# Four-layer cross-attention kernel: a 16-head layer walked in groups of four heads, with its scores and values in three rounded passes

## Chip, cores and metric

One Trainium2 chip, one of its cores. The metric is the device time of one execution in microseconds, the median of several runs. Engines are called by the profile's names: PE is TensorE's products, PEld its weight loads, DVE is VectorE, ACT ScalarE, POOL GpSimd, SP SyncE, which issues most transfers.

## What is computed

x has 4 batches of 256 tokens with 256 features, the context 4 batches of 64 tokens. Four layers follow one another; all work in float32. Layer 0 and layer 1 are cross-attentions with 16 and 32 heads, then comes layer 2, which is a third and a fourth attention of the same form and an MLP, then layer 3 (16 heads of 16, and an MLP). The change is in layer 2's two attentions:

```python
def _cross_attention(q_in, kv_in, wq, bq, wk, bk, wv, bv, wo, bo, bias_k, bias_v):
    qh = (q_in @ wq + bq).reshape(b, q_len, H, K)          # H = 16 heads, K = 128
    kh = (kv_in @ wk + bk).reshape(b, t, H, K)
    vh = (kv_in @ wv + bv).reshape(b, t, H, K)
    kh = jnp.concatenate([kh, broadcast(bias_k)], axis=1)  # one more key for all
    vh = jnp.concatenate([vh, broadcast(bias_v)], axis=1)
    logits = jnp.einsum('bqhk,bthk->bhqt', qh, kh) / sqrt(K)
    weights = softmax(logits)
    ctx = jnp.einsum('bhqt,bthk->bqhk', weights, vh).reshape(b, q_len, H * K)
    return ctx @ wo + bo

h = layer_norm(x, ln1); x = x + _cross_attention(h, context, weights 1)
h = layer_norm(x, ln2); x = x + _cross_attention(h, context, weights 2)
h = layer_norm(x, ln_mlp); x = x + gelu(h @ w_fc1 + b_fc1) @ w_fc2 + b_fc2
```

## The kernel before

Everything stays on the core. The program is written per engine by hand, and each engine runs its list in order; semaphores tie them together. PSUM is three "wide" buffers of 1024 columns and two "narrow" ones of 512, handed out by `Ring`: `take_wide` and `take_narrow` give the buffer used longest ago among those named, and the product waits until it is drained.

Layer 2's queries are never formed. For each head n, `head_products2` makes keys and values of the context, in three passes on float32r operands: weights and context are each split in a high part (rounded to float32r) and a low part (the rest), and high x high, low x high and high x low are added in PSUM (`PARTS`). ScalarE makes the high part of the weights (`weights_high`), VectorE the low part (`kv_low`). ScalarE adds the bias on the way out (`head2`). Then the key product G = wq^T k (L860) and, for each pair of heads, the value product VW = v wo (L873) are formed with full float32 products, each of which is two records in the profile. wq has been multiplied by the norm's scale on POOL (`multiply_wq`), with a shift from `query_shift` on VectorE and `shift_wq` on ScalarE.

`precompute2(a)` does this for all 16 heads of attention a, `attend2(a)` then runs the attention: for each of the 8 blocks q of 128 tokens, the scores of 16 heads x 64 keys (`scores2`, L890, 4 full products of 512 columns), softmax, transposes of the probabilities (`turn_probs`, L570) and the values (L912, 8 full products of 256 columns). The order is precompute2(0), attend2(0), precompute2(1), attend2(1), mlp(1). The softmax: VectorE takes the maxima from PSUM (`front2`, L1498) and shifts half of the heads; ScalarE makes the exponentials (`exp2`, L1250, L1254); VectorE sums and takes the reciprocal (`middle`); POOL multiplies (`normalize`, L1792); ScalarE copies the transposed probabilities (`probs_turned`, L1111). VectorE adds the result to x, takes its statistics (`stat`, L1407) and, after POOL's rstd (L1768), normalizes it (`norm`, L1420).

At the layer's ends: layer 1's normalized x gets gamma and beta on POOL (L1918, L1919, the "affine" pair) after layer 1's last step. Before the MLP's first half can run to its end, VectorE spreads layer 3's values in eight copies (L1728), which wait for a clear on POOL (L1932); the `up` groups (L518) need the input's parts (`x_parts`, L1452, L1454), the `down` products (L537) the split hidden values (L1468, L1469). `up(0, 0)` begins with three idle products (L470).

## Time and profile before

| | us |
|---|---|
| median of 3 runs | 744.71 |
| lowest and highest | 742.63, 745.23 |
| profiled execution | 744.77 |
| its span | 743.0 |
| PE, PEld busy | 676.0, 480.8 |
| DVE, ACT, POOL busy | 487.4, 362.9, 311.9 |

The span is what the profiler recorded from first to last instruction; 1.77 us of the execution's time lie around it. Busy times of one engine are unions of its records. By code, layer 0 takes 0 to 219 us, layer 1 to 310.6, layer 2's attentions to 567.2 (precompute to 374.2, attend to 437.6, precompute to 500.6, attend to the end), its MLP to 626, layer 3 the rest.

### The profile page before, as it was taken

How to read it: one execution, taken by the hardware profiler on the slowest of the kernel's cores; microseconds unless marked ns; L12 is line 12 of the kernel's file. 1: busy time of each engine (PE TensorE's matmuls, PEld its weight loads, DVE VectorE, ACT ScalarE, POOL GpSimd, SP SyncE). 2: the span in 40 equal slices, each digit the busy share in tenths (PEclk: the TensorE clock that was granted, in tenths of full speed). 3: DMA queues.
4: the chain of work that ended last, by engine and by line, in shares of the span. 5: the costliest groups of instructions: out<-in, count | busy, mean ns of one | idle time of the engine just before them, and what ended most of it. 6: DMA issues, size and time to landing. Idle time of an engine off the chain costs nothing.

```text
span 743.0 us, 11768 instructions
## 1 busy us (share of the span) xinstructions
PE 676.0 (91%) x4312; PEld 480.8 (65%) x4312; DVE 487.4 (66%) x848; ACT 362.9 (49%) x963; POOL 311.9 (42%) x306
## 2 busy tenths in 40 slices
PE   8789999898998887699999999999998999987898
PEld 7555556466983554567746877764776897455698
DVE  4356568757359999856555774436587774698544
ACT  2144444437344777555656535746651422585311
POOL 5034264534017999375135556004356223483100
PEclk9788999999999999999999999999999999998999
DMA  7955675000015000072420002230000003000000
GB/s 201 252 157 159 152 208 139 2 30 1 1 50 178 1 0 3 0 228 86 143 84 1 2 1 85 86 115 0 1 0 1 1 2 113 1 1 1 0 29 30
DMA packets 41010, 47.24 MB, mean 64 GB/s; under 512 B 5793, under 2 KB 35066, under 8 KB 40954
## 3 DMA queue, kind: packets, MB, share of 16 engines
q1 hardware_dynamic: 39784, 45.47, 20.9%
q10 hardware_dynamic: 1170, 1.02, 0.6%
q8 instruction: 35, 0.57, 0.3%
q14 instruction: 21, 0.17, 0.1%
HBM read 38.24 MB, written 8.13 MB: 62 GB/s over the span
## 4 chain that ended last, share of the span: by engine, by line
PE 62%; DVE 24%; ACT 5%; issue 3%; POOL 3%; DMA 2%; ACTq 0%; SPq 0%; DVEq 0%; POOLq 0%
PE narrow_ps L537 9%; PE wide_ps L518 8%; PE wide_ps L890 7%; PE narrow_ps L912 6%; PE wide_ps L832 5%; PE narrow_ps L720 5%; PE wide_ps L873 4%; DVE mx L1488 3%; DVE scoresb L1484 3%; PE wide_ps L570 3%; PE wide_ps L860 3%; DVE sums L1508 2%; PE wide_ps L656 2%; DVE mx L1570 2%; DVE region L1643 2%
## 5 line engine op out<-in xcount | busy, mean ns | idle before, releaser
L1768 POOL TENSOR_TENSOR rstd<-veps,mhalf 128x1 f32<-128x1 f32 x56 | 33.2, 594 | 163.4 <-DVE veps L1412 157.2
L1792 POOL TENSOR_TENSOR probs<-scoresb,rcp 128x1024 f32<-128x1024 f32 x36 | 70.2, 1950 | 26.9 <-DVE rcp L1513 26.8
L1111 ACT ACTIVATE probsT<-wide_ps 128x1024 f32<-128x1024 f32 x40 | 41.1, 1027 | 63.5 <-PE wide_ps L570 63.4
L537 PE MATMUL narrow_ps<-wstream_r,hidden 128*128 128x256 f32 x576 | 70.9, 284 | 0.3 <-DVE xB L1440 0.3
L537 PEld LDWEIGHTS narrow_ps<-wstream_r,hidden 128*128 128x128 f32 x576 | 70.4, 191 | 1.1 <-DVE xB L1440 0.5
L518 PE MATMUL wide_ps<-xq_r,wstream_r 128*128 128x512 f32 x192 | 63.7, 415 | 3.2 <-DVE xq_r L1452 3.2
L1570 DVE TENSOR_REDUCE mx<-wide_ps 128x2 f32<-128x640 f32 x64 | 49.5, 817 | 22.5 <-PE wide_ps L656 22.4
L570 PEld LDWEIGHTS wide_ps<-ident,probs 128*128 128x128 f32 x320 | 36.5, 143 | 42.3 <-issue 39.7
L570 PE MATMUL wide_ps<-ident,probs 128*128 128x128 f32 x320 | 43.1, 278 | 20.6 <-POOL probs L1792 16.3
L832 PE MATMUL wide_ps<-scoresb_r,probs_r 128*128 128x256 f32 x256 | 54.2, 295 | 6.5 <-DVE wstream_r L1624 4.2
L890 PE MATMUL wide_ps<-region,actT 128*128 128x512 f32 x128 | 57.3, 595 | 1.4 <-ACT scoresb L1250 1.4
L912 PE MATMUL narrow_ps<-region,probsT 128*128 128x256 f32 x256 | 57.7, 379 | 0.0
L1168 ACT ACTIVATE scoresb<-wide_ps,col 128x512 f32<-128x512 f32 x48 | 30.4, 685 | 55.0 <-PE wide_ps L518 54.7
L1764 POOL TENSOR_TENSOR xB<-xB,rows 128x256 f32<-128x256 f32 x40 | 30.3, 765 | 54.4 <-DVE rows L1695 53.8
L832 PEld LDWEIGHTS wide_ps<-scoresb_r,probs_r 128*128 128x128 f32 x256 | 41.6, 189 | 17.1 <-issue 10.5
L912 PEld LDWEIGHTS narrow_ps<-region,probsT 128*128 128x128 f32 x256 | 47.5, 190 | 5.8
L1624 DVE TENSOR_TENSOR wstream_r<-wstream,probs_r 128x256 fp32r<-128x256 f32 x64 | 30.7, 523 | 30.3 <-ACT probs_r L1323 30.3
L1781 POOL TENSOR_TENSOR scoresb<-scoresb,mx 128x768 f32<-128x768 f32 x24 | 36.8, 1535 | 26.5 <-DVE negmx L1489 26.4
L518 PEld LDWEIGHTS wide_ps<-xq_r,wstream_r 128*128 128x128 f32 x192 | 37.5, 199 | 12.9 <-DVE xq_r L1452 4.4
L1250 ACT ACTIVATE scoresb<-wide_ps,negmx 128x64 f32<-128x64 f32 x128 | 39.3, 336 | 12.6 <-DVE negmx L1499 12.5
L1440 DVE TENSOR_TENSOR xB<-narrow_ps,xB 128x256 f32<-128x256 f32 x48 | 20.1, 419 | 34.5 <-PE narrow_ps L537 23.6
L890 PEld LDWEIGHTS wide_ps<-region,actT 128*128 128x128 f32 x128 | 23.8, 190 | 28.9 <-issue 23.9
(198 smaller groups left out, 1591.0 us busy)
## 6 DMA issues: line engine op xcount, KB each, us to landing
wstream<-in_L_xattn_wk SPq DMA_DIRECT2D x8, 512.0 KB, 3.9
wstream<-in_L_xattn_wv SPq DMA_DIRECT2D x8, 512.0 KB, 5.2
wstream<-in_L_xattn_wo SPq DMA_DIRECT2D x8, 512.0 KB, 3.9
qrow<-qscratch SPq DMA_DIRECT2D x16, 192.0 KB
xq<-in_wqT SPq DMA_DIRECT2D x6, 512.0 KB, 4.9
kscratch<-kparts SPq DMA_DIRECT2D x8, 320.0 KB, 2.5
qscratch<-qparts SPq DMA_DIRECT2D x8, 256.0 KB, 3.1
wstream<-in_L_xattn_mlp_w SPq DMA_DIRECT2D x4, 512.0 KB, 4.3
```

The lines of the kernel that those rows point to most:

```text
L518: m = mm(ps[:, j * 512:(j + 1) * 512], w1[pw][:, kc, f * P:(f + 1) * P], xparts[px][:, kc, half * 512:(half + 1) * 512], start=kc == 0 and ...
L537: m = mm(ps[:, 0:D], hidden[:, ph, f, qoff((q + i) % 4)], w2[pw][:, f, :], start=f == 0 and part == 0, stop=f == NF - 1 and part == 2)
L570: m = nc.tensor.transpose(ps[:, j * P:(j + 1) * P], probs[:, u % 2, j * P:(j + 1) * P], ident[:])
L720: m = mm(ps[32 * j:32 * j + 32, o:o + S], lhs, rhs, start=k in (0, 5), stop=k in (4, 7))
L832: last = mm(ps[:, m * 256:(m + 1) * 256], w[:, m, kc, :], cparts[:, part, kc, :], start=kc == 0 and i == 0, stop=kc == NC - 1 and i == 2)
L890: m = mm(ps[:, g * 512:(g + 1) * 512], actT[:, c, qoff(q)], G[:, c, 8 * g:8 * g + 8, b * T:(b + 1) * T], start=c == 0, stop=c == NC - 1)
L912: m = mm(ps[:, 0:D], probsT[:, u % 2, r * P:(r + 1) * P], VW[:, q // 2, r, :], start=r == 0, stop=r == 7)
L1111: nc.scalar.activation(dst, src, ACT.Identity, **kw).then_inc(ring.drained[ring.slot(key)], 1)
L1250: ins = nc.scalar.activation(scoresb[:, u % 3, h * T:(h + 1) * T], wide_ps[:, wide.slot(key), h * T:(h + 1) * T], ACT.Exp, scale=SCALE2, b ...
L1570: v.tensor_reduce(mx0[:, half % 2, qh, pl:pl + 3:2], ps[:, :, 0:KEYS0], AX, ALU.max).then_inc(wide.drained[wide.slot(key)], 1)
L1781: g.tensor_tensor(s3[:, DIRECT:], s3[:, DIRECT:], mx[:, u % 3, DIRECT:].unsqueeze(2).broadcast_to([P, 16 - DIRECT, T]), ALU.subtract).then ...
L1792: g.tensor_tensor(probs[:, u % 2, :].rearrange("p (h k) -> p h k", h=16), s3, rcp[:, u % 3, :].unsqueeze(2).broadcast_to([P, 16, T]), ALU. ...
```

## The change

Both attentions of layer 2 are walked as one list of 16 steps. A step is four heads and half of the tokens (four blocks of 128): `ORDER2`. Four blocks x four heads x 64 keys fill one wide buffer, as one block x 16 heads did. The products of the weights (now by pairs p of heads, 0 to 15 over both attentions) stand between the steps: step s carries pair s + 3. G and VW hold two groups of four heads and are kept as high and low parts; x and the probabilities get low parts too, so scores and values are made in three rounded passes. The result of each step is added to x. The lows of the weights move from VectorE to POOL, layer 1's affine pairs into POOL's loop of layer 1 (all but one), the MLP's lows of fc1 and fc2 from VectorE to POOL, the heads' PSUM from wide to narrow buffers.

```diff
+ORDER2 = [(g, t) for g in range(6) for t in range(2)] + [(6, 0), (7, 0), (6, 1), (7, 1)]
...
-        G = region[:, 0:NC * H2 * NK2].rearrange("p (c h k) -> p c h k", c=NC, h=H2)
-        VW = region[:, 8192:8192 + 8192].rearrange("p (b r n) -> p b r n", b=B, r=8)
+        G = [[x.rearrange("p (c h k) -> p c h k", c=NC, h=GROUP) for x in slot] for slot in parts2(0)]
+        VW = [[x.rearrange("p (b r n) -> p b r n", b=B, r=2) for x in slot] for slot in parts2(4096)]
...
+            def scores2(s, slot=0):
+                g, t = ORDER2[s]
+                ps, filled = take_wide(("S", base["2"] + s), among=(slot,))
+                pe.wait_ge(*wide.empty((("ln", 2 + g // 4), t)))
+                for n in range(GROUP * g, GROUP * g + GROUP):
+                    pe.wait_ge(*narrow.empty(("G", n)))
+                for i in range(4):
+                    q = 4 * t + i
+                    b = q // 2
                     for c in range(NC):
-                        m = mm(ps[:, g * 512:(g + 1) * 512], actT[:, c, qoff(q)],
-                               G[:, c, 8 * g:8 * g + 8, b * T:(b + 1) * T], start=c == 0, stop=c == NC - 1)
+                        for j, (pg, px) in enumerate(PARTS):
+                            m = mm(ps[:, i * 256:(i + 1) * 256], xparts[px][:, c, qoff(q)],
+                                   G[g % 2][pg][:, c, :, b * T:(b + 1) * T],
+                                   start=c == 0 and j == 0, stop=c == NC - 1 and j == 2)
...
+            def attended2(s):
+                g, t = ORDER2[s]
+                ps, filled = take_wide(("out", s), among=(1,))
...
+                for i in range(4):
+                    b = (4 * t + i) // 2
+                    for r in range(2):
+                        for j, (pv, pp) in enumerate(PARTS):
+                            m = mm(ps[:, i * D:(i + 1) * D], turned_[pp][:, (2 * i + r) * P:(2 * i + r + 1) * P],
+                                   VW[g % 2][pv][:, b, r, :], start=r == 0 and j == 0, stop=r == 1 and j == 2)
...
-            precompute2(0)
-            attend2(0)
-            precompute2(1)
-            attend2(1)
+            for p in range(2):
+                heads2(p)
+                keys2(p)
+                values2(p)
+            tokens2(2, 0, 0)
+            scores2(0)
+            heads2(2)
+            keys2(2)
+            values2(2)
+            tokens2(2, 1, 1)
+            for s in range(11):
+                p = s + 3
+                if s == 7:
+                    heads2(p)
+                    turn2(s)
+                    keys2(p)
+                    attended2(s)
+                    tokens2(3, 0, 0)
+                    values2(p)
+                    scores2(8)
+                elif s == 8:
+                    heads2(p)
+                    keys2(p)
+                    values2(p)
+                    tokens2(3, 1, 1)
+                    scores2(9)
+                    turn2(s)
+                    attended2(s)
+                else:
+                    scores2(s + 1)
+                    heads2(p)
+                    turn2(s)
+                    keys2(p)
+                    if s == 5:
+                        bias_value_row(0)
+                    values2(p)
+                    attended2(s)
+            scores2(12)
...
+            scores2(13)
+            turn2(12)
+            scores2(14, 2)
+            bias_value_row(1)
+            attended2(12)
+            turn2(13)
+            scores2(15)
+            attended2(13)
+            turn2(14, 2)
+            attended2(14)
+            turn2(15, 2)
+            tokens2(4, 0, 0)
+            attended2(15)
             mlp(1, 4)
...
+            turned_high2(12)
+            exp2(base["2"] + 13)
+            exp2(base["2"] + 14)
+            for chunk in range(2):
+                mlp_high1(chunk)
+            turned_high2(13)
+            exp2(base["2"] + 15)
+            for chunk in range(2, 4):
+                mlp_high1(chunk)
+            turned_high2(14)
+            turned_high2(15)
```

Three places show how the engines' lists moved. In the rows, `kv_low` is L1624 before and L2150 now, rstd L1768 and L2003, an affine pair L1918, L1919 and L2136, L2137, `multiply_wq` L1805, L1808 and L2040, L2043, `norm` L1420 and L1546.

First POOL, from the end of layer 1 on, before:

```order
L1768 TENSOR_TENSOR rstd<-veps,mhalf 128x1 x3
L1918 TENSOR_TENSOR xn<-xn,rows 128x256
L1919 TENSOR_TENSOR xB<-xn,rows 128x256
...
L1768 TENSOR_TENSOR rstd<-veps,mhalf 128x1 x2
L1805 TENSOR_TENSOR wprod<-xq,rows 128x1024
L1808 TENSOR_TENSOR xq<-xq,rows 128x1024
L1768 TENSOR_TENSOR rstd<-veps,mhalf 128x1 x4
```

and now:

```order
L2003 TENSOR_TENSOR rstd<-veps,mhalf 128x1
L2136 TENSOR_TENSOR xn<-xn,rows 128x256
L2137 TENSOR_TENSOR xB<-xn,rows 128x256
L2150 TENSOR_TENSOR wstream_r<-wstream,wsmall_r 128x4x128
L2150 TENSOR_TENSOR wstream_r<-wstream,wkrep_r 128x4x128
L2136 TENSOR_TENSOR xn<-xn,rows 128x256
L2137 TENSOR_TENSOR xB<-xn,rows 128x256
L2003 TENSOR_TENSOR rstd<-veps,mhalf 128x1 x4
L2150 TENSOR_TENSOR wstream_r<-wstream,wsmall_r 128x4x128
L2150 TENSOR_TENSOR wstream_r<-wstream,wkrep_r 128x4x128
L2040 TENSOR_TENSOR wprod<-xq,rows 128x1024
L2043 TENSOR_TENSOR xq<-xq,rows 128x1024
```

The weights' lows (on VectorE before) stand behind rstd operations and the last affine pair.

Second POOL, from the last steps of attention to the spreads of layer 3, now (L2027 is `normalize`, L1999 a row added to x, L244 a low of the MLP's weights, L2212 the clear):

```order
L2027 TENSOR_TENSOR probs<-scoresb,rcp 128x1024 x2
L1999 TENSOR_TENSOR xB<-xB,rows 128x256 x4
L2027 TENSOR_TENSOR probs<-scoresb,rcp 128x1024
L244 TENSOR_TENSOR wstream_r<-wstream,wstream_r 128x1024
L1999 TENSOR_TENSOR xB<-xB,rows 128x256 x4
L244 TENSOR_TENSOR wstream_r<-wstream,wstream_r 128x1024
L2027 TENSOR_TENSOR probs<-scoresb,rcp 128x1024
L2003 TENSOR_TENSOR rstd<-veps,mhalf 128x1 x4
L244 TENSOR_TENSOR wstream_r<-wstream,wstream_r 128x1024 x2
L2003 TENSOR_TENSOR rstd<-veps,mhalf 128x1 x4
L1999 TENSOR_TENSOR xB<-xB,rows 128x256 x8
L2212 MEMSET region 128x1024
```

Before, the rows were added in pairs between the first normalizations, and row adds of the MLP one by one behind each token block.

Third VectorE, from the MLP's input parts to the spreads, before:

```order
L1420 TENSOR_SCALAR xn<-xB,mv,rstd 128x256
L1452 CAST xq_r<-actT 128x2x512
L1454 TENSOR_TENSOR actT_r<-actT,xq_r 128x2x512
L1728 COPY region<-v 64x8x16 x8
L1468 CAST hidden<-scoresb 128x1024
```

and now (L1859 adds the last step's result, L1533 is the first of three operations of `stat`):

```order
L1578 CAST xq_r<-actT 128x2x512
L1580 TENSOR_TENSOR actT_r<-actT,xq_r 128x2x512
L1859 TENSOR_TENSOR xB<-wide_ps,xB 128x1024
L1533 BN_STATS stats<-xB 128x6
...
L1546 TENSOR_SCALAR xn<-xB,mv,rstd 128x256 x4
L1963 COPY region<-v 64x8x16 x8
L1594 CAST hidden<-scoresb 128x1024
```

The second half's add, statistics and normalizations stand between the parts and the spreads.

## Rows read from the trace of the kernel before

**Rows 1.** Busy time by stretch: us, then each engine's busy us, TensorE's clock, DMA share, GB/s.

```profile
219.00:310.60 91.60, 74.36 (x516) 42.19 (x515) 86.52 (x141) 60.23 (x183) 71.63 (x50) 1.00 0.14 47
310.60:567.20 256.60, 245.93 (x1389) 176.68 (x1390) 159.01 (x327) 145.47 (x456) 106.54 (x108) 1.00 0.19 60
```

**Rows 2.** Timeline of TensorE, one attention step: start us, us, line, tiles, records.

```profile
401.22 1.04 PE L570 MATMUL wide_ps<-ident,probs 128*128 128x128 f32 x8
402.09 3.62 PE L912 MATMUL narrow_ps<-region,probsT 128*128 128x256 f32 x16
405.55 3.60 PE L890 MATMUL wide_ps<-region,actT 128*128 128x512 f32 x8
408.98 1.04 PE L570 MATMUL wide_ps<-ident,probs 128*128 128x128 f32 x8
```

**Rows 3.** Timeline of TensorE, two heads before attention.

```profile
326.36 1.03 PE L860 MATMUL wide_ps<-scoresb,wstream 128*128 128x256 f32 x4
327.32 1.95 PE L873 MATMUL wide_ps<-wstream,scoresb 128*64 128x256 f32 x16
329.20 0.39 PE L832 MATMUL wide_ps<-scoresb_r,probs_r 128*128 128x256 f32 x1
```

**Rows 4.** Chain of waits: rounded products of 256 and of 512 columns.

```profile
187.42 11.56 PE narrow_ps L537 x96
...
600.43 8.19 PE wide_ps L518 x36
```

**Rows 5.** Timeline of ScalarE, one attention step, its first and last instruction.

```profile
402.29 1.02 ACT L1111 ACTIVATE probsT<-wide_ps 128x1024 f32<-128x1024 f32 x1 [3.58 <-PE wide_ps L570]
...
405.63 0.68 ACT L1254 ACTIVATE scoresb<-scoresb 128x512 f32<-128x512 f32 x1
```

**Rows 6.** Groups by line and shape: count, busy us, mean ns of one, idle before.

```profile
L1764 POOL TENSOR_TENSOR xB<-xB,rows 128x256 f32<-128x256 f32 x40 | 30.3, 765 | 54.4 <-DVE rows L1695 53.8 <-DVE xn L1420 0.7
...
L1407 DVE BATCH_NORM_STATS2 stats<-xB 128x6 f32<-128x256 f32 x48 | 20.4, 426 | 1.4
...
L1498 DVE TENSOR_REDUCE mx<-wide_ps 128x16 f32<-128x1024 f32 x16 | 19.6, 1225 | 31.6 <-PE wide_ps L890 31.4
...
L1805 POOL TENSOR_TENSOR wprod<-xq,rows 128x1024 f32<-128x1024 f32 x3 | 7.3, 2432 | 0.0
```

**Rows 7.** Timeline of VectorE and of POOL, the spreads for the last layer.

```profile
572.33 8.08 DVE L1728 COPY region<-v 64x128 f32<-64x128 f32 x8
...
572.18 8.15 POOL L1826 TENSOR_TENSOR region<-kT,head 128x512 f32<-128x512 f32 x8
```

**Rows 8.** Timeline of POOL, a pair of steps of the second layer.

```profile
266.50 1.47 POOL L1781 TENSOR_TENSOR scoresb<-scoresb,mx 128x768 f32<-128x768 f32 x1 [0.57 <-DVE negmx L1489]
...
271.38 1.57 POOL L1781 TENSOR_TENSOR scoresb<-scoresb,mx 128x768 f32<-128x768 f32 x1 [0.34 <-DVE negmx L1489]
...
272.91 1.90 POOL L1792 TENSOR_TENSOR probs<-scoresb,rcp 128x1024 f32<-128x1024 f32 x1
...
275.38 1.47 POOL L1781 TENSOR_TENSOR scoresb<-scoresb,mx 128x768 f32<-128x768 f32 x1 [0.57 <-DVE negmx L1489]
```

**Rows 9.** Timeline of POOL, one affine pair to the next.

```profile
319.82 0.74 POOL L1918 TENSOR_TENSOR xn<-xn,rows 128x256 f32<-128x256 f32 x1
...
321.32 0.73 POOL L1918 TENSOR_TENSOR xn<-xn,rows 128x256 f32<-128x256 f32 x1
```

**Rows 10.** Timeline of TensorE, the first head product of the third layer.

```profile
310.60 0.36 PE L832 MATMUL wide_ps<-scoresb_r,probs_r 128*128 128x256 f32 x1 [0.95 <-DVE wstream_r L1624]
```

**Rows 11.** Timeline of TensorE and of VectorE, start of the MLP behind attention.

```profile
567.17 2.74 PE L470 MATMUL wide_ps<-rows,ident 128*128 128x512 f32 x6
...
588.58 3.64 PE L537 MATMUL narrow_ps<-wstream_r,hidden 128*128 128x256 f32 x29
...
584.17 0.69 DVE L1452 CAST xq_r<-actT 128x1024 fp32r<-128x1024 f32 x1
```

More of the change, by code:

```diff
@@ L105, in sb, with both @@
             return ctx.enter_context(nc.sbuf_tensor(name, shape, dt))
+        def both(name, shape):
+            with nc.sbuf_tensor(name + "_r", shape, F32R) as rounded:
+                pass
+            return sb(name, shape), rounded
         def sem(name):
@@ L1353, in attend2 @@
-            def attend2(a):
-                u0 = base["2a" if a == 0 else "2b"]
-                for step in range(-3, NQ):
-                    if step >= 0:
-                        probs_turned(u0 + step)
-                    if step + 3 < NQ:
-                        exp2(u0 + step + 3)
-                    if a == 1 and 2 <= step < 6:
-                        if step == 2:
-                            act.wait_ge(load["mlp2"], 32)
-                            act.wait_ge(*wide.full(("VW", 1, 7)))
-                        mlp_high(nc.scalar.copy, 1, step - 2).then_inc(w_high, 1)
@@ new lines, in mlp_high1 @@
+            def mlp_high1(chunk):
+                act.wait_ge(load["mlp2"], 32)
+                act.wait_ge(*narrow.full(("vsum", 7)))
+                mlp_high(nc.scalar.copy, 1, chunk).then_inc(w_high, 1)
+            act.wait_ge(folded, 8)
+            weights_high(0)
+            shift_wq(0)
+            for p in range(2):
+                heads2(p)
+                weights_high(p + 1)
+                shift_wq(p + 1)
+                value_high2(p)
+            plain_turned(2, 0)
+            heads2(2)
```

616 lines of the change are left out of this document (387 added, 229 removed).

## Prediction, made before the changed kernel ran

> **What bounds the kernel now.** I read the busy time by stretch first [rows 1]. In the second attention layer (219 to 310.6 us) VectorE works 86.52 of 91.60 us and TensorE 74.36: VectorE bounds it. In the third layer (310.6 to 567.2 us), which the change rewrites, TensorE works 245.93 of 256.60 us and no other engine over 159.01. So nearly all of it is TensorE's own work, and only what shortens or delays TensorE counts.
>
> Then I read the pitch, from start to start, of TensorE's groups [rows 2]: an attention step of one block of 128 tokens is 0.87 us of transposes, 3.46 of values, 3.43 of scores. A score product of 512 columns is two records, so 4 source products cost 3.43 us. Before attention each head's key product takes 0.96 us and a pair's value product 1.88 [rows 3]. A rounded product of 256 columns runs at 11.56 / 96 = 0.120 us [rows 4]; a head's 12 are 1.45 us.
>
> TensorE's work from 310.6 to 567.2 us: 32 heads x 1.45 = 46.4; 32 x 0.96 = 30.7; 16 x 1.88 = 30.1; scores 16 x 3.43 = 54.9; values 16 x 3.46 = 55.4; 16 + 5 turns of 0.87 = 18.3; bias rows some 6: 241.8. So about 15 us are waits.
>
> **Term 1, three rounded passes.** The changed step holds four heads and half the tokens: 4 x 2 x 3 = 24 rounded products for scores, as many for values, each 24 x 0.120 = 2.89 us, 16 steps as before. 110.3 becomes 92.5: minus 17.8 us. Work is then 224.0.
> The Trainium skill, "TensorE: Matmul & The Clock Gate", section "Back-to-back issue gap", gives columns / 2.4 + 2.5 ns; by that a pass is an estimated 0.109 us, the 768 passes cost 8.5 us less, and the time would be 754. The trace has 0.120 for such a chain, and that is used.
>
> **Term 2, the new step.** A middle step is scores 2.89, two heads 2.90, turn 0.87, keys 1.92, values 1.88, attended 2.89 = 13.35 us. ScalarE in it: two heads of keys and values, the turned copy, two weight copies, an exponential pass, two shifts and the value copy. The turned copy and exponential pass take 4.02 us together, from 402.29 to 405.63 + 0.68 [rows 5]; the rest are copies under 1 us: about 8.5. VectorE: front 2.1, four 1024-wide passes on PSUM at about 1.2 [rows 6], the split of two keys 2.6 (four passes of half that width), sums 1.1, shift 0.7: about 11. POOL: two lows at 8.15 / 8 = 1.02 [rows 7], a normalization of 1.90, half of two products of 2.43 [rows 6]: 6.4. All fit under 13.35, so I take TensorE as the bound there and the waits as nothing. They are covered by keys and values products between turn and attended (3.8 us, against 2.3 of ScalarE and VectorE).
>
> Not covered are the places where the interleaving starts, changes layer or ends. I walked each with the pitches above.
>
> **Term 3, layer before.** Seven of eight affine pairs move into POOL's second-layer loop. Its pair of steps, 266.50 to 275.38, lasts 8.88 us, with POOL idle 0.34 + 0.57 [rows 8]. An affine pair costs 1.5 (319.82 to 321.32) [rows 9]. POOL then needs 7.97 + 1.5 = 9.5 a pair: plus 0.64 on four pairs, **2.6 us**. Bounds: 0 if the loop absorbs it, 1.5 x 4 = 6.
>
> **Term 4, first heads.** TensorE began at 310.60 after VectorE's low parts [rows 10]. The lows are now POOL's, queued behind the last affine and the last rstd, which waits for VectorE's last statistics. VectorE reaches these an estimated 1.4 us earlier than before, since it no longer makes the lows, at about 312.6; then rstd to 313.3 and the first low (1.02) to 314.4: TensorE starts 3.8 us after 310.60, **3.8 us**.
>
> **Term 5, first three pairs.** VectorE's four normalizations of x read and write SBUF beside POOL. Eight copies of VectorE beside eight POOL products took 8.08 and 8.15 us, in turn about [rows 7]; one normalization next to a 2.43 us product thus waits for it. On a clock that starts with the first head: VectorE's normalizations end at 13 instead of 8.5, the first value low at 14 frees the buffer for the second pair's values, both keys' split, value low and token low follow to 20, and the first scores start there (TensorE had nothing else from 17.5). POOL's third pair of weight lows stands behind four rstd, which wait for statistics that VectorE makes behind that token low: ready at 24.5, wanted at 22.6. The second token half is turned at 33 and its low part, behind the exponential pass and the value copy on ScalarE, is there at 36.8, when the second scores start. TensorE works 25.5 of about 36.8 us: **11.3 us** of waits. From below 6, if the engines do not block one another.
> The Trainium skill, "SBUF — State Buffer", section "SBUF: two separate sides", says that whichever of the two engines starts first holds the shared port pair for its whole instruction; taken alone, that would let VectorE's four, queued back to back, run through, and with an estimated 3 us less in term 5 the time would be 759.
>
> **Term 6, change of layer** (steps 7 and 8). Attended work waits behind four statistics (0.43 for the first of three operations [rows 6], an estimated 0.78 with the two small ones), both token halves' turns stand before scores that need their low part, and VectorE has a key split, a value low and the added product in front of it: 39.1 us for 29.1 of work, **10 us**.
>
> **Term 7, end.** The last bias row of values is added after the scores of step 14, POOL adds the four rows (0.76 each [rows 6], 3.0) after normalization 13, and step 12's result waits for that: TensorE idles some 6.5. Step 14's turned copy waits behind two MLP weight copies and an exponential pass (5.4), and the last step behind four normalizations (3.9): **15.8 us**. From below 9, if POOL's rows come free earlier.
>
> End of attention: 310.6 + 2.6 + 3.8 + 224.0 + 11.3 + 10 + 15.8 = 578.1 against 567.2: **plus 10.9**.
>
> **Term 8, MLP start.** From 567.17 to 588.58 TensorE took 21.4 us: three idle products, five up groups, a turn [rows 11]. VectorE's eight spreads ran 572.33 to 580.41, then two hidden splits, then the second half's parts at 584.17 [rows 7, 11]: just in time. Now statistics and normalizations of the whole second half, and POOL's eight row adds and clear, stand between the last attended product and the spreads: add 1.2 + statistics 3.1 + rest of POOL to 12.1, spreads 8.1, splits 3.8, parts 1.9: 25.9, plus 2.4 for the fifth up group = 28.3. **Plus 6.9**. Bounds 4 to 10.
>
> Sum: 744.77 + 10.9 + 6.9 = **762.6**; the profiled execution is 0.06 above the median of the runs (744.71), so 762.5. After the MLP nothing changes. The weight loads move too: SP waits for a group's last head, key and bias row and loads the group two further; each has over 20 us, at 4 to 5 us per load, so nothing. Cold starts of TensorE after the longer gaps are unpriced: at the MLP start the five up groups took 21.4 - 2.6 - 0.9 = 17.9 against 60 x 8.19 / 36 = 13.7 [rows 4], so up to 4 us, of which 2 were waits; two more such places add 0 to 5.
>
> **Rivals.**
> A: the waits overlap. Term 3 is 0, term 5 is 6, term 7 is 9: minus 14.7, **748**. For it: the terms stand in a row, and an early wait may hide a late one. Against: each is at another place, with TensorE behind in program order.
> B, the other side: covers hold. TensorE waits hardly more in the third layer than its 15 us of before, and the spreads are finished while TensorE idles in the end: 744.8 - 17.8 + 4 + 2 = **733**. The waits of terms 3 to 7 are then 19 us, and 2 of term 8 are left. The sign turns where terms 3 to 7 total under 26 us instead of 43.5 (the old waits 15 + 17.8 saved - 6.9 of term 8). For it: 13.35 us of TensorE work in each step cover every other engine. Against: three places where four tokens' normalization lies between attended and turn with nothing else in TensorE's queue.
> C: the middle step is bound by another engine, VectorE blocked by POOL's 2.43 us products: 1 to 2 us on each of 11 steps, **778**. For it: 11 of 13.35 us are used. Against: only its small SBUF operations are blocked.
> D: the rounded passes gain nothing, since a pass moves pieces of 64: 17.8 us back, **780**. The full products moved the same pieces at full pitch [rows 2].
>
> **Chances.** The forecast (755 to 772) 0.60, A 0.18, B 0.12, C 0.07, D 0.03. What a measurement can tell is 0.5%, 741.0 to 748.4. Of A two thirds lie inside it or above, of B all below: faster 0.12, same 0.12, slower 0.76. The range holds the forecast and most of A and C: **744 to 777**.
>
> **What would show it.** Right: scores and attended groups of 24 at 2.9 us; middle steps of 13.4 to 14 us; first head about 317; gaps before scores 0, 1, 8 and 9; a gap of 6 before turn 13; up group five held by the second half's parts; spreads beginning 12 us after the last attended product. Wrong: the end of attention before 567, or a wait in each middle step.

## The result and the profile after

The changed kernel takes 788.89 us (median of 4 runs, 787.50 to 793.73), the kernel before 743.79 us on the same chip: 1.062 times as long, 95% interval 1.056 to 1.067. The profiled execution took 787.50 us with a span of 785.8. The forecast was 762.5 us with a range up to 777: slower was right, but the loss is 45 us (43 by the profiled executions) where 18 were forecast.

From the page of the changed kernel, the totals and the clock granted to TensorE in 40 slices of 19.6 us:

```profile
span 785.8 us, 12671 instructions
...
PE 674.0 (86%) x4696; PEld 515.8 (66%) x4696; DVE 532.0 (68%) x852; ACT 362.6 (46%) x963; POOL 355.6 (45%) x342
...
PEclk9778999999999999899999999999968799997899
```

TensorE is busy 674.0 us, before 676.0. Slice 17 and slices 30 to 32 show a lower clock; before, the third layer stood at full clock throughout.

Busy time of the changed kernel by stretch (columns as in [rows 1]: length, then PE, PEld, DVE, ACT, POOL, clock, DMA share, GB/s). The cuts are the first head, scores 1, scores 7, scores 10, the wait before turn 13, the end of attention and the first `down` product:

```profile
219.00:320.14 101.14, 74.96 (x517) 42.00 (x515) 95.07 (x154) 61.04 (x185) 84.44 (x67) 0.98 0.13 43
320.14:360.16 40.02, 29.88 (x192) 23.58 (x193) 26.57 (x47) 18.61 (x47) 19.00 (x19) 0.91 0.24 77
360.16:449.38 89.22, 85.10 (x650) 74.40 (x651) 62.58 (x89) 49.99 (x167) 46.44 (x36) 0.96 0.22 72
449.38:504.67 55.29, 45.30 (x347) 39.29 (x345) 43.08 (x78) 28.44 (x87) 24.09 (x28) 0.97 0.18 58
504.67:565.00 60.33, 58.00 (x460) 51.14 (x458) 42.04 (x63) 35.34 (x127) 21.22 (x19) 1.00 0.14 45
565.00:600.34 35.34, 21.37 (x128) 20.72 (x129) 19.75 (x33) 11.71 (x28) 22.13 (x19) 0.76 0.00 0
600.34:630.50 30.16, 20.15 (x76) 14.77 (x75) 22.71 (x35) 7.69 (x11) 16.95 (x21) 0.78 0.00 1
630.50:785.80 155.30, 140.45 (x861) 108.86 (x859) 95.45 (x162) 58.76 (x136) 44.58 (x46) 0.94 0.06 21
```

The middle of the walk (504.67 to 565) is what was forecast: TensorE 58.0 of 60.3 us, clock 1.00. The loss stands at the start (10 of 40 us idle), at the change of layer (10 of 55), and at the end (14 of 35, at a clock of 0.76). Attention ends at 600.34 instead of 567.17 [rows 11].

TensorE's waits in that layer, first record behind each (in brackets the idle time and what ended it):

```profile
320.14 0.55 PE L849 MATMUL narrow_ps<-wsmall_r 128*128 128x256 f32 x1 [6.89 <-POOL wstream_r L2150]
...
341.60 0.48 PE L917 MATMUL wide_ps<-region_r,xq_r 128*128 128x256 f32 x2 [2.51 <-DVE actT_r L1844]
...
346.46 0.36 PE L849 MATMUL narrow_ps<-wsmall_r 128*128 128x256 f32 x1 [1.75 <-POOL wstream_r L2150]
...
360.16 0.47 PE L917 MATMUL wide_ps<-region_r,xq_r 128*128 128x256 f32 x2 [3.31 <-DVE actT_r L1844]
...
442.30 0.48 PE L888 MATMUL narrow_ps<-vwb,part 128*128 128x256 f32 x1 [2.44 <-DVE region_r L1799]
...
493.68 0.48 PE L917 MATMUL wide_ps<-region_r,xq_r 128*128 128x256 f32 x2 [2.51 <-issue]
...
501.76 0.47 PE L936 MATMUL wide_ps<-region_r,probsT_r 128*128 128x256 f32 x2 [2.60 <-DVE xn_r L1837]
...
570.55 0.69 PE L588 MATMUL wide_ps<-ident,probs 128*128 128x128 f32 x2 [6.48 <-DVE xB L1859]
...
586.05 0.55 PE L936 MATMUL wide_ps<-region_r,probsT_r 128*128 128x256 f32 x1 [5.30 <-DVE wsmall_r L1837]
...
595.91 0.47 PE L936 MATMUL wide_ps<-region_r,probsT_r 128*128 128x256 f32 x2 [1.92 <-DVE xn_r L1837]
...
624.90 0.76 PE L536 MATMUL wide_ps<-xq_r,wstream_r 128*128 128x512 f32 x1 [10.01 <-DVE xq_r L1578]
```

All but one stand where the prediction put a wait: scores 0 and 1, the weights' low (346.46), scores 9 and attended 8, turn 13, attended 14 and 15, up group five. The one that it did not have is the layer's bias row (442.30). What it had not counted either is what follows the waits. Single groups of the changed kernel by stretch: the two heads of the first pair, scores 3 in the middle of the walk, scores 9, turn 13, attended 14, up group five:

```profile
320.14:324.62 4.48, 4.48 (x25) 4.48 (x26) 0.83 (x5) 0.84 (x2) 4.40 (x7) 0.61 0.61 213
...
389.35:392.23 2.88, 2.88 (x26) 2.88 (x25) 2.68 (x3) 1.03 (x1) 1.84 (x1) 1.00 0.00 0
...
493.68:498.12 4.44, 4.44 (x24) 4.44 (x25) 0.00 (x0) 0.00 (x0) 0.00 (x0) 0.62 0.00 0
570.55:572.17 1.62, 1.62 (x8) 1.62 (x9) 0.96 (x3) 0.00 (x0) 0.51 (x1) 0.50 0.00 0
...
586.05:590.66 4.61, 4.61 (x24) 4.61 (x25) 1.80 (x6) 0.00 (x0) 3.59 (x5) 0.59 0.00 0
...
624.90:630.50 5.60, 5.60 (x12) 3.94 (x13) 4.77 (x5) 0.00 (x0) 0.00 (x0) 0.50 0.01 3
```

A scores group at full clock takes 2.88 us, as the 2.89 of term 1. Behind a wait it takes 4.44 at a mean clock of 0.62: much of it at 1.2 GHz, which is 0.5. Nine groups of attention are long in this way (also those at 346.46, 360.16, 442.93, 572.17 and 595.91). In order of time they lose, against their full-clock pitch, 1.65, 1.59, 1.57, 1.65, 1.56, 0.75, 1.84, 1.74 and 1.56, in sum **13.9 us**. A tenth is up group five in the MLP, 5.60 us at 0.50, where term 8 counted 2.4.

Two more sources of loss stand at the end of layer 1. Its loop on POOL, first and last shift, before:

```profile
235.45 1.47 POOL L1781 TENSOR_TENSOR scoresb<-scoresb,mx 128x768 f32<-128x768 f32 x1 [2.91 <-DVE negmx L1489]
...
298.04 1.57 POOL L1781 TENSOR_TENSOR scoresb<-scoresb,mx 128x768 f32<-128x768 f32 x1 [0.35 <-DVE negmx L1489]
```

and after, with what POOL does up to the first head:

```profile
235.50 1.47 POOL L2016 TENSOR_TENSOR scoresb<-scoresb,mx 128x768 f32<-128x768 f32 x1 [3.13 <-DVE negmx L1615]
...
301.13 1.57 POOL L2016 TENSOR_TENSOR scoresb<-scoresb,mx 128x768 f32<-128x768 f32 x1 [0.34 <-DVE negmx L1615]
...
316.73 0.55 POOL L2003 TENSOR_TENSOR rstd<-veps,mhalf 128x1 f32<-128x1 f32 x1 [1.96 <-DVE veps L1538]
317.25 0.72 POOL L2136 TENSOR_TENSOR xn<-xn,rows 128x256 f32<-128x256 f32 x1
318.05 0.73 POOL L2137 TENSOR_TENSOR xB<-xn,rows 128x256 f32<-128x256 f32 x1
318.73 1.26 POOL L2150 TENSOR_TENSOR wstream_r<-wstream,wsmall_r 128x512 fp32r<-128x512 f32 x1
```

The loop takes 65.6 instead of 62.6 us (3.0; term 3 had 2.6). The first low begins at 318.73, when the last rstd and an affine pair are through (the pair alone takes 1.5 us), while TensorE's last products of layer 1 ended at 313.25.

### The profile page after: what moved, and what is told of

It reads as the page before. It is cut to its first block, busy times and chain, and to the rows that moved or that the text cites. A ratio compares the mean times of both kernels' runs of the same rounds, so it can differ in the third digit from the quotient of the medians.

```text
span 785.8 us, 12671 instructions
## 1 busy us (share of the span) xinstructions
PE 674.0 (86%) x4696; PEld 515.8 (66%) x4696; DVE 532.0 (68%) x852; ACT 362.6 (46%) x963; POOL 355.6 (45%) x342
## 4 chain that ended last, share of the span: by engine, by line
PE 49%; DVE 30%; issue 7%; ACT 5%; POOL 5%; DMA 3%; ACTq 0%; SPq 0%; DVEq 0%; POOLq 0%
PE narrow_ps L555 8%; PE wide_ps L917 5%; PE narrow_ps L849 5%; PE wide_ps L536 5%; PE wide_ps L936 4%; PE narrow_ps L738 4%; DVE mx L1614 3%; DVE scoresb L1610 3%; DVE sums L1634 2%; PE wide_ps L588 2%; DVE xn L1546 2%; PE wide_ps L872 2%; DVE stats L1533 2%; DVE mx L1696 2%; PE wide_ps L674 2%
## 5 line engine op out<-in xcount | busy, mean ns | idle before, releaser
L2027 POOL TENSOR_TENSOR probs<-scoresb,rcp 128x1024 f32<-128x1024 f32 x36 | 68.6, 1905 | 63.6 <-DVE rcp L1639 63.4
L2003 POOL TENSOR_TENSOR rstd<-veps,mhalf 128x1 f32<-128x1 f32 x56 | 32.3, 581 | 127.9 <-DVE veps L1538 122.8
L1189 ACT ACTIVATE headbuf<-narrow_ps,col 128x256 f32<-128x256 f32 x64 | 26.9, 471 | 84.5 <-PE narrow_ps L849 84.5
L936 PE MATMUL wide_ps<-region_r,probsT_r 128*128 128x256 f32 x256 | 50.6, 298 | 11.8 <-DVE xn_r L1837 6.5
L917 PE MATMUL wide_ps<-region_r,xq_r 128*128 128x256 f32 x256 | 51.8, 302 | 10.0 <-DVE actT_r L1844 7.5
L936 PEld LDWEIGHTS wide_ps<-region_r,probsT_r 128*128 128x128 f32 x256 | 41.7, 201 | 17.2 <-issue 11.6
L917 PEld LDWEIGHTS wide_ps<-region_r,xq_r 128*128 128x128 f32 x256 | 43.6, 209 | 11.4 <-issue 6.7
L2150 POOL TENSOR_TENSOR wstream_r<-wstream,wsmall_r 128x512 fp32r<-128x512 f32 x16 | 20.4, 1276 | 59.6 <-ACT wsmall_r L1408 59.6
L536 PE MATMUL wide_ps<-actT_r,wstream_r 128*128 128x512 f32 x96 | 40.6, 423 | 1.3 <-DVE actT_r L1580 1.3
L1189 ACT ACTIVATE probsT<-wide_ps 128x1024 f32<-128x1024 f32 x24 | 24.6, 1024 | 31.5 <-PE wide_ps L588 31.4
L1634 DVE TENSOR_REDUCE sums<-scoresb 128x12 f32<-128x768 f32 (+1 forms) x40 | 33.6, 841 | 7.6 <-ACT scoresb L1332 6.4
L917 PE MATMUL wide_ps<-region_r,actT_r 128*128 128x256 f32 x128 | 38.4, 300 | 0.0
```

Of the source, the lines that this page charges most:

```text
L536: m = mm(ps[:, j * 512:(j + 1) * 512], w1[pw][:, kc, f * P:(f + 1) * P], xparts[px][:, kc, half * 512:(half + 1) * 512], start=kc == 0 and ...
L917: m = mm(ps[:, i * 256:(i + 1) * 256], xparts[px][:, c, qoff(q)], G[g % 2][pg][:, c, :, b * T:(b + 1) * T], start=c == 0 and j == 0, stop= ...
L936: m = mm(ps[:, i * D:(i + 1) * D], turned_[pp][:, (2 * i + r) * P:(2 * i + r + 1) * P], VW[g % 2][pv][:, b, r, :], start=r == 0 and j == 0 ...
L1189: nc.scalar.activation(dst, src, ACT.Identity, **kw).then_inc(ring.drained[ring.slot(key)], 1)
L1634: link(v.tensor_reduce(sums[:, u % 3, first:], s3[:, first:], AX, ALU.add))
L2027: g.tensor_tensor(probs[:, u % 2, :].rearrange("p (h k) -> p h k", h=16), s3, rcp[:, u % 3, :].unsqueeze(2).broadcast_to([P, 16, T]), ALU. ...
```

## The experiments

The times are medians; the ratio is to the kernel before on the same chip. The kernels ran on several chips, and the kernel before had medians from 743.79 to 747.97 us on them, so a difference of two medians from different chips can be off by some 4 us. "Stretch" is read from each trace: from the end of layer 1's last projection to the first `down` product of the MLP, 309.65 to 588.58 = 278.9 us before, 313.25 to 630.50 = 317.2 after. It leaves out what precedes, which varies from one execution to the next (last section). The last column starts earlier, at layer 1's last shift on POOL.

| kernel | median us | ratio, 95% interval | stretch us | from the last shift us |
|---|---|---|---|---|
| kernel before | 743.79 | | 278.9 | 290.5 |
| changed kernel | 788.89 | 1.062 (1.056 to 1.067) | 317.2 | 329.4 |
| first lows early | 783.78 | 1.051 (1.044 to 1.057) | 310.1 | 323.6 |
| idle products | 781.03 | 1.045 (1.037 to 1.053) | 310.7 | 322.9 |
| full products | 802.98 | 1.077 (1.071 to 1.084) | 332.2 | 347.3 |
| four moves | 763.11 | 1.022 (1.016 to 1.028) | 296.0 | 309.5 |
| affine pairs after the loop | 789.31 | 1.061 (1.055 to 1.066) | 324.6 | 336.3 |
| seven moves | 747.27 | 1.004 (1.001 to 1.007) | 276.5 | 289.4 |
| seven moves, idle products | 746.25 | 1.001 (0.997 to 1.004) | 273.6 | 288.8 |
| end moved | 746.07 | 1.001 (0.998 to 1.004) | 273.0 | 288.1 |
| end moved, half of the affine pairs | 747.60 | 1.004 (1.002 to 1.007) | 274.4 | 286.8 |
| end moved, idle products | 743.02 | 0.997 (0.995 to 1.000) | 267.8 | 282.2 |
| the same, full products | 757.45 | 1.018 (1.012 to 1.024) | 284.1 | 297.1 |

The two columns differ because the start of the stretch moves by itself. From the last shift to the end of the last projection it is 12.1 us in the changed kernel and 13.0 in the seven moves, with TensorE's clock at 1.00; in full products, seven moves with idle products and end moved it is 15.2 us at a clock of 0.70, though none of these three changes that code. What VectorE and POOL do in the 2 to 3 us more no longer counts in the stretch. A difference of 3 us between two stretches is therefore not yet an effect of the edit; where it matters, the part that was edited is compared by itself below.

**First lows early.** POOL, and ScalarE's copies likewise:

```diff
                 if step >= 7 and step % 2:
                     affine1((step - 7) // 2)
+                if step == len(units1) + 1:
+                    kv_low(0)
...
             attend(base["1"], len(units1), 1, done1, None, rows_between1)
-            kv_low(0)
```

> Only the first two lows of the weights (and the two high copies ahead of them) move into the end of layer 1's loop, where POOL idled from 308.74 to 312.40 us. Theory (the start of the layer is a queue on POOL: the lows stood behind an affine pair and the last rstd): the first head product starts at about 313.5 instead of 320.14, the first scores some 5 us earlier, and the whole kernel is 5 to 7 us shorter than the changed one, near 783. Rival (VectorE, which is busy to 321.07 with layer 1's last statistics, bounds the start): heads start early but the first scores stay at about 341, the time stays within 2 us of 789.

The first head starts 2.0 us behind the last projection instead of 6.9. The two lows now stand in front of a rstd, so the last projection itself comes 1.4 us later (12.4 instead of 11.0 us behind the last shift). Counted from the last shift, the first head comes 3.5 us earlier, not 6.6, and the first scores 3.1, not 5. The median is 5.1 us lower and the stretch 7.1, where 5 to 7 were expected: the queue on POOL is confirmed, its size at the first head was expected too large. From the first head to scores 1 it takes 38.9 us, against 40.0: nothing takes the place of the wait.

**Idle products.**

```diff
                 ps, filled = take_wide(("out", s), among=(1,))
+                if s in (7, 8, 14):
+                    idle(ps, {7: 1, 8: 2, 14: 5}[s])
```

> Idle products of TensorE (0.86 us each at full clock) are put into eleven waits of the changed kernel, 33 in all, each wait filled to about its length: 7 before the first head, 2 and 3 before scores 0 and 1, 2 before head 4, 2 before the bias row, 1 and 2 before scores 8 and 9, 1 and 2 before attended 7 and 8, 7 before turn 13, 5 before attended 14. Nothing else moves. Theory (each longer wait is followed by a stretch at a lower granted clock, seen as groups of 4.6 to 4.9 us where warm ones take 3.0, in sum 14 us): those groups fall to 3.0 to 3.1, and the kernel is 9 to 14 us shorter, near 777. Rival (the slow groups have another cause, such as operands arriving late): they stay, and the time is 789 or up to 4 more.

Single groups of this kernel by stretch: the first head, scores 1, attended 14, and attended 15, whose wait got no idle product:

```profile
312.57:315.49 2.92, 2.92 (x25) 2.92 (x25) 0.84 (x5) 0.84 (x2) 2.84 (x4) 1.00 0.97 330
...
349.56:352.55 2.99, 2.99 (x25) 2.99 (x26) 2.89 (x5) 0.00 (x0) 1.87 (x2) 1.00 0.00 0
...
571.45:574.53 3.08, 3.06 (x25) 2.89 (x25) 0.88 (x3) 0.00 (x0) 2.05 (x2) 1.00 0.00 0
581.30:586.22 4.92, 4.92 (x24) 4.92 (x25) 1.78 (x2) 0.00 (x0) 0.00 (x0) 0.54 0.01 3
```

Where the wait was filled, the group behind it is at clock 1.00 and 2.9 to 3.1 us; where it was not, it is at 0.54 and 4.92. So the long groups come from the clock, and the clock from TensorE's idling. The size is smaller than expected in the trace: 6.5 us by the stretch, not 9 to 14. The medians differ by 7.9 us, the ratios by 1.7%, which is some 12 us, with intervals too wide to decide. The trace says where the difference went. Up to scores 7 the stretch is 6.1 us shorter, of 6.5 that the four long groups there had lost: nearly all came back. At the change of layer this kernel takes longer than the changed one (57.1 us from scores 7 to scores 10 instead of 55.3). There the two idle products ahead of attended 8 had to wait 2.51 us for their buffer themselves and then stood in front of it: attended 8 starts 6.03 us behind turn 8 instead of 3.64, and its group is at a clock of 0.83. Behind attended 12, 2.2 of 5.9 us came back, with attended 15 still long.

**Full products.**

```diff
-                        for j, (pg, px) in enumerate(PARTS):
-                            m = mm(ps[:, i * 256:(i + 1) * 256], xparts[px][:, c, qoff(q)],
-                                   G[g % 2][pg][:, c, :, b * T:(b + 1) * T],
+                        m = mm(ps[:, i * 256:(i + 1) * 256], xparts[0][:, c, qoff(q)].bitcast(F32),
+                               G[g % 2][0][:, c, :, b * T:(b + 1) * T].bitcast(F32),
```

> Scores and values of the third layer's steps use one full float32 product of the high parts instead of three rounded passes of high and low parts; the low parts are still made, but not used, so the output lacks what they carry. Walk, waits and all other engines as in the change. Theory (three passes are 0.36 us against 0.43 for a full product): the groups take 3.45 instead of 2.89 us, 32 of them plus 17.6, of which the waits at the start and the end hide a few: plus 13 to 17, near 803. Rival (the passes gain nothing in this walk, since its pitch is set by another engine or by small pieces): 789 within 3.

14.1 us by the medians, 15.0 by the stretch, 13 to 17 expected: the rounded passes give what term 1 said, less what the waits hide (this kernel's output lacks what the low parts carry). Rival D is out.

**Four moves.** The first lows early, and:

```diff
             turn2(12)
+            bias_value_row(1)
             scores2(14, 2)
-            bias_value_row(1)
...
             turned_high2(13)
             exp2(base["2"] + 15)
+            turned_high2(14)
             for chunk in range(2, 4):
                 mlp_high1(chunk)
-            turned_high2(14)
...
+            bias_rows2(1, 0, 10)
             normalize(base["2"] + 13)
-            bias_rows2(1, 0, 10)
...
+            def residual1(q):
+                stream_norm(5, q, q - 1 if q else None, ("down", 1, q), xB, 5)
+                if q < B:
+                    spread3(q)
```

> Four moves together: the first lows early (as in the first of these runs); the last bias row of values formed before scores 14 and added by POOL before normalization 13; ScalarE's copy of turn 14 ahead of the MLP's third and fourth weight copy, with VectorE's low of turn 14 and sums 15 ahead of statistics; and VectorE's spreads for layer 3 out of the way, two at a time behind the first four results of the MLP's second product. Theory (the waits lie apart, and each comes back when its cause goes): minus 6, minus 6, minus 2 and minus 8 to 9, in sum minus 22, near 767. Rival (one wait hides behind another, the next in line takes its place): less than 10 back, 779 or more.

25.8 us by the medians, 21.2 by the stretch, 22 expected: the waits are apart, and each came back. TensorE in this kernel, the first head, turn 13 and up group five:

```profile
314.23 0.55 PE L849 MATMUL narrow_ps<-wsmall_r 128*128 128x256 f32 x1 [2.44 <-POOL wstream_r L2163]
...
561.17 0.52 PE L588 MATMUL wide_ps<-ident,probs 128*128 128x128 f32 x3 [2.83 <-POOL probs L2038]
...
601.87 0.47 PE L536 MATMUL wide_ps<-xq_r,wstream_r 128*128 128x512 f32 x1 [0.76 <-DVE xq_r L1582]
```

6.89, 6.48 and 10.01 us have become 2.44, 2.83 and 0.76; attended 14, the fourth place, starts 7.2 us behind attended 13 instead of 9.2. From the end of attention to `down` it is 21.3 us, as before the change.

**Affine pairs after the loop.**

```diff
-                if step >= 7 and step % 2:
-                    affine1((step - 7) // 2)
...
-            affine1(NQ - 1)
+            for q in range(NQ):
+                affine1(q)
```

> The seven affine pairs of layer 1 go back behind its loop on POOL; everything else as in the change. Theory (each pair on POOL lengthens layer 1's loop, and the rest of the start is a queue on POOL): from the first to the last shift of layer 1, 65.6 us in the changed kernel and 62.6 before, it is 62.6 again; the first head product starts 3 us earlier on that clock, but eight pairs of 1.5 us now stand ahead of the third layer's statistics, so the first scores come 8 us later than that: the whole is 2 to 6 us slower than the changed kernel, 791 to 795. Rival (the affine pairs cost nothing in the loop, or their place after it is covered by the first heads): 786 to 789.

First and last shift of layer 1 in this kernel:

```profile
233.54 1.48 POOL L2016 TENSOR_TENSOR scoresb<-scoresb,mx 128x768 f32<-128x768 f32 x1 [3.13 <-DVE negmx L1615]
...
296.12 1.57 POOL L2016 TENSOR_TENSOR scoresb<-scoresb,mx 128x768 f32<-128x768 f32 x1 [0.34 <-DVE negmx L1615]
```

62.6 us, as before the change: the affine pairs are the whole of term 3. The start gives it back: from the first head to scores 1 47.8 us instead of 40.0. By the stretch 7.4 us are lost and the loop gains 3.0; the median (789.31, no different from 788.89) is above the rival's 786 to 789 by a hair and below the expected 791 to 795. On the total neither is shown; on the mechanism both halves are.

**Seven moves.** The four, and on all engines alike (here TensorE):

```diff
                 keys2(p)
+                if p == 1:
+                    tokens2(2, 0, 0)
                 values2(p)
-            tokens2(2, 0, 0)
...
+                    values2(p)
+                    attended2(s)
+                    if p in (5, 7, 9, 13):
+                        bias_value_rows(p // 2)
                     if s == 5:
                         bias_value_row(0)
-                    values2(p)
-                    attended2(s)
...
+                    tokens2(3, 1, 1)
                     values2(p)
-                    tokens2(3, 1, 1)
                     scores2(9)
                     turn2(s)
+                    heads2(12)
                     attended2(s)
```

and `kv_low(2)` ahead of `multiply_wq(2)` on POOL.

> The four moves of before and three more. At the start: turn of the first token half ahead of the second pair's values, turn of the second half ahead of the third pair's, and POOL's product for the third group of wq behind the third pair's lows. In the steps: bias rows of values behind attended instead of ahead of it, the first layer's bias row too. At the change of layer: token half 0's low ahead of the added product, half 1's turn ahead of the pair's values, and the next two heads between turn 8 and attended 8. Theory (these waits of TensorE are only an order of lists, not another engine's load): from the first head to the end of the last attended product 272 us become 272 - 6 (start) - 2 (first cold group) - 5 (bias rows, with the cold group behind the longest) - 6 (change of layer, one cold group) = 253, and the kernel is near 744, as before the change. Rival (VectorE or ScalarE bounds these places, their operations only change places): less than 8 back, 755 or more.

From the first head to the end of attention 253.3 us (314.68 to 567.93), where 253 were expected; the kernel is at 747.27, 41.6 us below the changed one. One step of it shows VectorE and POOL holding each other up. VectorE's four normalizations (L1546, here L1556), in the changed kernel at the start and at the second token half:

```profile
328.70 5.67 DVE L1546 TENSOR_SCALAR xn<-xB,mv,rstd 128x256 f32<-128x256 f32 x4
...
354.98 1.38 DVE L1546 TENSOR_SCALAR xn<-xB,mv,rstd 128x256 f32<-128x256 f32 x4
```

and in the seven moves at the start:

```profile
323.21 1.86 DVE L1556 TENSOR_SCALAR xn<-xB,mv,rstd 128x256 f32<-128x256 f32 x4
```

In the first case POOL makes its two products of 2.42 and 2.36 us at the same time (from 328.70), in the second nothing from 355.04 on, in the third the rest of one low. Of the four operations in the first case, the first two last 2.58 and 2.52 us, each as long as one of POOL's products, and the other two 0.40 each: 5.67 us for what takes 1.38 alone. The Trainium skill, "SBUF — State Buffer", section "SBUF: two separate sides", says that the two engines' shared ports are locked for a whole instruction; by that rule, the trace agrees. The prediction's reading of it, that four operations queued back to back would run through (759 us), is refuted by the 5.67 us: POOL gets in between them.

**Seven moves, idle products.**

```diff
             attended2(12)
+            idle_in(0, 3, "t13")
             turn2(13)
```

> As the seven moves, with idle products in three waits that are left: 2 before the first head, 3 before turn 13, 3 before attended 14. Theory (the group behind a longer wait runs at 1.2 GHz): up to three groups fall from 4.6 to 3.1 us, 2 to 4 us less than without. Rival (the time behind these waits is set by VectorE's and POOL's chain, not by the products): 0 to 1 us.

2.9 us by the stretch, 1.0 by the medians; the intervals of the two ratios overlap, so by the times it stays open. The stretch overstates it: 1.5 of the 2.9 us stand between scores 9 and scores 10, where both kernels have the same code and the same wait of 1.72 us, and only in the trace of the seven moves is the group behind it long (4.44 us). From attended 12 to `down` it is 51.5 instead of 53.3 us. And two of the three groups that the idle products were to shorten were not long in the seven moves. The scores behind turn 13 took 2.96 us. Attended 14 in the four moves, behind a wait of 3.30 us:

```profile
572.10:576.52 4.42, 4.42 (x25) 4.42 (x26) 4.08 (x17) 0.47 (x1) 3.40 (x4) 0.61 0.02 4
```

and in the seven moves, behind a wait of 3.29 us:

```profile
552.52:555.59 3.07, 3.07 (x25) 2.89 (x25) 2.80 (x13) 0.47 (x1) 2.05 (x2) 1.00 0.00 0
```

**End moved**, on the seven moves without idle products:

```diff
             scores2(15)
+            turn2(14, 2)
             attended2(13)
-            turn2(14, 2)
             attended2(14)
             turn2(15, 2)
+            attended2(15)
             tokens2(4, 0, 0)
-            attended2(15)
```

> The seven moves and, at the end of attention: sums 13 ahead of the front of step 14 on VectorE; turn 14 ahead of attended 13 on TensorE, its copy ahead of exponentials 15 on ScalarE and its low ahead of the added product; attended 15 ahead of the last token turn, with its low ahead of four normalizations. Theory (waits of 2.8, 3.3, 2.1 and 1.9 us there are the order of VectorE's and ScalarE's lists): from the end of attended 12 to the start of the MLP's first up group 3 + 5 us less, 739 to 742 in all, faster than the kernel before by 0.3 to 0.8%. Rival (VectorE's 18 us of work behind front 15 bound this end, in any order): within 2 us of the seven moves, 745 to 749.

The median is 1.2 us lower, within 2 us of the seven moves: the rival's time holds, and the expected 739 to 742 are out. The stretch is 3.5 us shorter, but 1.5 of it again stand at scores 9, where nothing was changed. In the part that was moved, from attended 12 to `down`, it is 50.6 instead of 53.3 us: 2.7 us, where 8 were expected. Turn 13 waits 3.36 us instead of 2.83 (the added product of step 12 now comes behind sums 13 and the front of step 14), attended 15 2.46 instead of 1.92.

**End moved, half of the affine pairs.** Pairs 0 to 3 in the loop, 4 to 7 behind the second pair's lows:

```diff
-                if step >= 7 and step % 2:
+                if step in (7, 9, 11, 13):
...
+            for q in range(4, NQ):
+                affine1(q)
             kv_low(2)
+            rstds2(2, 1)
+            kv_low(3)
             multiply_wq(2)
-            rstds2(2, 1)
-            kv_low(3)
```

> As the one with the moved end, and only four affine pairs of layer 1 in its loop, the other four behind the lows of the second pair, with the product for the third group of wq behind the second four statistics. Theory (each pair in the loop costs 3.0/7 = 0.43 us, and POOL idles 10 us at the start): loop of layer 1 64.3 instead of 65.6 us, one to two more from the pairs that stood between its last statistics, first heads to second scores no longer than 32.1 us: 2 to 4 us less than with the moved end alone. Rival (as with all pairs behind the loop, what the loop gains the start gives back): no difference.

From first to last shift it is 65.6 us still, not 64.3. The expectation miscounted: the trace of the changed kernel has only three pairs ahead of the last shift, 1.0 us each (term 3 had four at 0.64), and the moved ones stood behind it. The first head comes 0.6 us behind the last projection, but from there to scores 1 it takes 37.0 instead of 32.0 us. What layer 1's end gains the start gives back; the rival holds.

**End moved, idle products.**

```diff
-            softmax_sums2(13)
             softmax_front2(14)
+            softmax_sums2(13)
             add_attended2(12)
...
             turn2(15, 2)
+            idle_in(0, 2, "a15")
             attended2(15)
```

> As the kernel with the moved end, but with the front of step 14 again ahead of sums 13 on VectorE, and idle products in four waits: 2 before the first head, 3 before turn 13, 1 before attended 14, 2 before attended 15. Theory (the wait before turn 13 is 2.8 instead of 3.4 us in that order, and three groups of 4.4 to 4.6 us come down to 3.1): 2 to 4 us less, 742 to 744, faster than the kernel before by 0.2 to 0.5%. Rival (VectorE and POOL set the end of these stretches): 745 to 747, no difference from the kernel before.

743.02 us. This kernel by stretch, first head to scores 1, to the end of attention, to `down`:

```profile
317.74:349.60 31.86, 27.96 (x192) 21.20 (x192) 25.31 (x57) 17.79 (x46) 21.02 (x22) 0.95 0.31 100
349.60:562.21 212.61, 203.53 (x1588) 177.93 (x1587) 166.01 (x260) 124.72 (x406) 114.00 (x100) 1.00 0.18 58
562.21:582.87 20.66, 18.68 (x83) 13.66 (x81) 18.72 (x29) 9.14 (x13) 14.89 (x16) 1.00 0.00 1
```

The clock is 1.00 from scores 1 to `down`. The whole is 0.3% faster than the kernel before, with an interval that just reaches 1.000: the best version found, and no difference that could be promised. The stretch is 11.1 us shorter than before the change, the whole span only 3.2 (739.8 against 743.0). The loop of layer 1 takes back 3.0, the way from its last shift to the end of its last projection 2.8 (14.4 us against 11.6, at a clock of 0.76), and the part behind the first `down` product 2.5 (156.9 us against 154.4); 0.4 the other way stand before layer 1's loop. Of the 2.5 us, 1.3 are a wait inside the first `down` products, which the kernel before does not have.

**The same, full products.**

> The same kernel with one full float32 product in place of three rounded passes in scores and values (output without the low parts, which are still made). Theory (with its waits gone the walk shows the whole price of full products, 32 groups by 0.55 us): plus 16 to 18 us, 760 to 762, against plus 14 for the same edit in the changed kernel. Rival (other engines now bound the steps): plus 10 or less.

14.4 us by the medians, 16.3 by the stretch, against 14.1 and 15.0 in the changed kernel: the rival is out, and the expected 16 to 18 are met by the stretch alone. So the walk without the rounding is 1.8% slower than the kernel before even with its waits moved away: all that it can earn is in the passes. The passes in the old walk were not tried.

## Why the prediction was wrong

Measured against the profiled execution: 787.5 - 762.6 = 24.9 us more than forecast.

- **The clock after a wait** is the step that failed. The prediction said that cold starts of TensorE "are unpriced", put them at 0 to 5 in all and at nothing in the sum. Nine groups lose 13.9 us. The mechanism is shown by the idle products; in that kernel 6.5 us of it came back in the trace, for the reasons given there. The row for it was there: the MLP's start, where up to 2 us beside the waits were seen. A forecast with 40 us of waits at some ten places should have priced one at each.
- **Term 2, the middle step** was right in its size: 13.21 us from scores 2 to scores 3 (376.14 to 389.35), 13.35 forecast. "Waits nothing" was not: before each bias row of values TensorE waits 0.56 us for a narrow buffer (five times), before the layer's bias row 2.44, before attended 11 0.74: 6.0 us. That these waits are only the order of the lists is shown by the seven moves.
- **Term 4, first heads**: 3.8 forecast, 6.5 measured (19.0 us from the last shift to the first head, 12.6 before). VectorE's last statistics came at 316.65, where 312.6 and term 3 give 315.2, and the sum had left out the affine pair of 1.5 us between the last rstd and the first low. With term 3 (3.0 for 2.6) 3.1 more. Term 3 is near by luck: three pairs stand ahead of the last shift and cost 1.0 us each, not four at 0.64.
- **Terms 5, 6 and 7** were right as waits: 9.8 us for 11.3, 9.3 for 10, 14.9 for 15.8, each at the place named. TensorE's work in the walk was 2.3 us more than counted; where it lies was not followed.
- **Term 8**: 30.2 us from attention to `down`, 28.3 forecast; 1.9 more. This too is the clock: up group five begins after 24.6 us instead of 25.9, but takes 5.6 instead of 2.4. The rest of the kernel took 0.9 more.
- **Term 1** was right: 2.88 us for a scores group, 2.93 for an attended one. The Trainium skill's figure ("TensorE: Matmul & The Clock Gate", section "Back-to-back issue gap") would make a group 2.6; the trace after says 0.120 us a pass again, so the measurement decides.

Sum: 13.9 + 6.0 + 3.1 + 1.9 + 0.9 + 2.3 - 3.1 (terms 5 to 7 over) = 25.0.

Rival A (waits overlap) had 0, 6 and 9 us in terms 3, 5 and 7; they are 3.0, 9.8 and 14.9, and in the four moves 21.2 us of stretch came back where 22 were expected of separate waits. Rival C (a middle step bound by another engine) fell 13.21 us from start to start, rival D with the full products. Rival B asked for terms 3 to 7 under 26 us; as an order of lists it was within reach (seven moves), but not in this kernel.

## What to carry to other kernels

Price a wait of the bounding engine twice: its length, and the slower group that can follow it (most often about 1.6 us here, 2.6 behind turn 13, and nothing behind some waits). When a walk interleaves two kinds of work, cost the middle once, then each place where the cover is missing, start, change, end; there, look in the lists for an operation that stands ahead of what TensorE waits for without need. Seven such moves were needed only to make up for what the new order had lost: with the saving of 18 us in the products the kernel is then as long as before (1.004). The passes alone, in the old order, may be the better change; no run shows it.

## What the runs showed of the hardware

- In the changed kernel waits of 6.89, 6.48 and 5.30 us were followed by groups that start at half the clock. Behind waits of 3.31, 2.44, 1.92 and one of 2.51 us (scores 9), and at 346.46 behind 1.75, TensorE started at full clock and fell to the lower one within a microsecond. Behind another wait of 2.51 (scores 0), and behind 2.60 (attended 8) and 1.63 (scores 8), the group ran at 1.00. The same wait of 3.3 us before attended 14 had a group at 0.61 behind it in the four moves and one at 1.00 in the seven. So a single wait's length does not tell it.
- Executions of one program differ before the changed code: the first shift of layer 1 came between 227.9 and 239.7 us in six traces whose code up to there is the same, with a granted clock of 0.95 and 0.81 in the first 100 us. The same happens at the end of layer 1 (12.1 us at a clock of 1.00 or 15.2 at 0.70 for the same code). A stretch cut out of one trace shuts out the first, but not the second; a difference of 3 us needs the edited part by itself, or more traces.
